# Attention by tokens: each head's 128 stationary queries in two column halves of 64

### Which function is being tuned?

```python
q = (x @ Wq + bq).reshape(b, n, H, HD)          # k and v alike
scores = jnp.einsum('bqhd,bkhd->bhqk', q, k) / jnp.sqrt(HD)
scores = scores + mask                          # -1e9 where adj is 0
attn = softmax(scores, axis=-1)
out = jnp.einsum('bhqk,bkhd->bqhd', attn, v).reshape(b, n, d)
x = layernorm(x + out @ Wo + bo)                # second layer: layernorm(x + out)
```

### What does the change do?

`attend_tokens` and `last_attention` call a new helper, which makes two matmuls where one was: queries 0 to 63 of a head go to the output partitions 0 to 63, queries 64 to 127 to the partitions 64 to 127. Both stream the same 64 value columns. The order of heads, the banks, the waits and the signals are the same.

```diff
+            def head_tokens(bank, a, b, h):
+                cols = slice(h * HD, (h + 1) * HD)
+                for t in range(2):
+                    queries = by_head(prob_t[b][:], a, b)[:, h % 2, h // 2, 2 * t:2 * t + 2].rearrange("p n q -> p (n q)")
+                    last = pe.matmul(ring[bank][t * HD:(t + 1) * HD, cols], queries, v_of(a, b)[:, cols],
+                                     start=True, stop=True)
+                return last
...
                 for h in range(i * NC, (i + 1) * NC):
-                    cols = slice(h * HD, (h + 1) * HD)
-                    last = pe.matmul(ring[HALF_ATTENTION[i]][:, cols],
-                                     by_head(prob_t[QB - 1][:], LAST, QB - 1)[:, h % 2, h // 2].rearrange("p n q -> p (n q)"),
-                                     v_of(LAST, QB - 1)[:, cols], start=True, stop=True)
+                    last = head_tokens(HALF_ATTENTION[i], LAST, QB - 1, h)
...
-                for c in range(NC):
-                    for e in range(2):
-                        h = 2 * c + e
-                        cols = slice(h * HD, (h + 1) * HD)
-                        last = pe.matmul(ring[att_bank(a, b)][:, cols],
-                                         by_head(prob_t[b][:], a, b)[:, e, c].rearrange("p n q -> p (n q)"),
-                                         v_of(a, b)[:, cols], start=True, stop=True)
+                for h in range(H):
+                    last = head_tokens(att_bank(a, b), a, b, h)
```

### Where does the old version spend its time?

How to read it: one execution, slowest core, us unless ns; L and a number is a source line. 1 busy time by engine, 2 the same in 40 slices (tenths; PEclk the granted TensorE clock), 3 DMA queues, 4 the chain that set the end, 5 groups by cost and what they waited for, 6 DMA issues and landing times.

```text
span 419.4 us, 7329 instructions; the slowest of 8 cores (411.0 to 419.4 us)
## 1 busy us (share of the span) xinstructions
PE 403.7 (96%) x2426; PEld 343.5 (82%) x2426; DVE 256.9 (61%) x901; ACT 201.3 (48%) x644; POOL 170.5 (41%) x163
## 2 busy tenths in 40 slices
PE   7999699999999999999999999999999999799995
PEld 6887488888889888898888888889888888688894
DVE  3619950576915678164795759518972994776342
ACT  3755833491335904269442781428642962731100
POOL 2003760653635556264074388423531451142210
PEclk9999889999999999999999999999999999776876
DMA  8978845122585235794527745573559246584503
GB/s 200 304 211 239 129 135 152 52 51 67 149 200 140 52 90 152 190 265 127 132 62 176 186 113 125 152 205 92 127 114 255 76 112 151 149 225 90 138 12 138
DMA packets 53462, 60.14 MB, mean 143 GB/s; under 512 B 6272, under 2 KB 37760, under 8 KB 53376
## 3 DMA queue, kind: packets, MB, share of 16 engines
q1 hardware_dynamic: 52320, 58.36, 54.7%
q10 hardware_dynamic: 1104, 1.31, 0.9%
HBM read 27.93 MB, written 15.73 MB: 104 GB/s over the span
## 4 chain that ended last, share of the span: by engine, by line
PE 67%; issue 9%; SPq 8%; DVE 7%; DMA 4%; POOL 2%; ACT 1%; POOLq 0%; DVEq 0%
PE ring L515 32%; PE ring L524 24%; PE ring L551 4%; PE ring L562 4%; DMA x_raw<-x_feat 3%; SPq L370 2%; DVE prob L932 2%; PE ring L595 2%; ACT prob L776 1%; SPq L362 1%; POOL norm L1188 1%; DVE x_turned L912 1%; DVE w_lo_o L867 1%; DVE xt_hi L890 1%; SPq L467 1%
## 5 line engine op out<-in xcount | busy, mean ns | idle before, releaser
L776 ACT ACTIVATE prob<-prob,neg_max 128x128 f32<-128x128 f32 x256 | 99.0, 392 | 16.2 <-DVE neg_max L932 16.2
L1180 POOL TENSOR_TENSOR prob<-prob,inv_sum 128x512 f32<-128x512 f32 x64 | 67.5, 1080 | 63.9 <-DVE inv_sum L940 63.9
L932 DVE CUSTOM_DVE_ANT_0 prob<-ring,mask 128x128 f32<-128x128 f32 x256 | 55.2, 285 | 36.8 <-PE ring L551 29.4
L756 ACT ACTIVATE k_full<-ring,bk_col 128x512 f32<-128x512 f32 x32 | 38.0, 1216 | 70.2 <-PE ring L515 70.2
L1170 POOL TENSOR_TENSOR xt_lo<-x_raw,xt_hi 128x512 fp32r<-128x512 f32 x29 | 40.1, 1391 | 76.6 <-DVE xt_hi L890 76.6
L890 DVE CAST xt_hi<-x_raw 128x512 fp32r<-128x512 f32 x29 | 23.3, 818 | 59.8 <-DMA x_raw<-x_feat 59.2
L524 PE MATMUL ring<-w_hi_v,xt_hi 128*128 128x512 f32 x124 | 51.7, 417 | 1.0 <-DVE neg_max L932 1.0
L1188 POOL TENSOR_TENSOR norm<-norm,minus_half 128x1 f32<-128x1 f32 x32 | 19.8, 617 | 78.1 <-DVE norm L1006 70.0
L524 PE MATMUL ring<-w_lo_v,xt_hi 128*128 128x512 f32 x124 | 50.1, 404 | 0.0
L524 PE MATMUL ring<-w_hi_v,xt_lo 128*128 128x512 f32 x124 | 50.0, 403 | 0.0
L515 PE MATMUL ring<-xt_hi,w_hi_q 128*128 128x512 f32 x128 | 49.8, 389 | 0.0
(11 more groups left out here) (108 smaller groups left out, 721.5 us busy)
## 6 DMA issues: line engine op xcount, KB each, us to landing
prob_t<-prob SPq DMA_DIRECT2D x64, 128.0 KB, 2.7
x_raw<-x_feat SPq DMA_DIRECT2D x30, 256.0 KB, 4.9
prob_t<-prob_t SPq DMA_DIRECT2D x60, 128.0 KB, 2.7
x_res<-x_tok SPq DMA_DIRECT2D x28, 256.0 KB, 5.4
x_feat<-x_turned SPq DMA_DIRECT2D x64, 64.0 KB, 2.2
x_tok<-x_res SPq DMA_DIRECT2D x16, 256.0 KB, 2.7
out<-x_res SPq DMA_DIRECT2D x10, 256.0 KB, 3.1
prob<-w_q SPq DMA_DIRECT2D x2, 512.0 KB, 8.0
```

Source lines behind the costliest of these rows:

```text
L756: act.activation(key_columns(m), key_bank_view(s, m), ACT.Identity, bias=bk_col[layer_of(s)][:, m:m + 1]).then_inc(k_set, 1)
L776: last = act.activation(prob[b][:, i, n, :], prob[b][:, i, n, :], ACT.Exp, bias=neg_max[b][:, i, n:n + 1], scale=-1.0, accum_out=row_sum[b ...
L932: last = dve.tensor_tensor_reduce(prob[b][:, i, n, :], score_bank(b, i)[:, n, :], mask[layer][:], -SCALE, BIG, ALU.add, ALU.min, neg_max[b ...
L1180: pool.tensor_tensor(prob[b][:, i], prob[b][:, i], inv_sum[b][:, i, :].unsqueeze(2).to_broadcast([P, NC, NODES]), ALU.mult).then_inc(norm_ ...
```

### How fast was the old version?

| | |
|---|---|
| time, median of 3 runs | 422.07 us (421.36 to 424.03) |
| the profiled execution, its own time | 421.23 us |
| its span on the slowest core | 419.4 us |
| spans of the 8 cores | 411.0 to 419.4 us |
| PE busy | 403.7 us (96%) |
| PEld busy (weight loads, beside PE) | 343.5 us (82%) |
| DVE busy | 256.9 us (61%) |
| mean granted TensorE clock, that core | 0.953 |

### Did it help?

The kernel now needs 4.1% less time.

The changed kernel takes 404.92 us (median of 5 runs), the kernel before 421.36 us (median of 5 runs beside it). The ratio is 0.959, with a 95% interval from 0.956 to 0.962: 4.1% faster. The ratio leaves out one of the five runs of the changed kernel, of 423.97 us, in which one die ran at a lower granted clock. In the profiled executions the mean span of the eight cores fell from 416.4 to 400.4 us, and the slowest from 419.4 to 403.1 us.

What follows compares the result with a forecast made beforehand. The prediction took TensorE to bound the last step. Seven graphs at 1.8 us each give 12.6 us, of which about 12 are kept: 422 - 12 = 410 us, with a range of 403 to 426 us.

Steps and rivals of the forecast that it cites:

- TensorE bounds the last step, and what it saves comes off the end.: Last step: TensorE waits once, 3.0 us, then runs unbroken from 335 us; savings shorten the end if probabilities arrive early enough.
- The load of 128 queries that lie 8 floats apart sets the 0.24 us from one matmul record to the next, not the array's clock.: Attention by tokens: the strided weight load, not column streaming or clock, sets 0.24 us per record, about 27 us in all.
- A pair of halves takes about 0.13 us, a graph about 2.0 us, seven graphs 12.6 us less.: Attention by tokens: halves load and stream together, so 16 pairs take about 2.0 us instead of 3.8; 7 x 1.8 = 12.6.
- The other side: Attention loads stay serial on one shared path, doubled records add 4.5 us: 426.5 us; slower by over 1% had chance 0.20.
- The clock may fall less with shorter stretches, which is not counted.: TensorE's granted clock in the last step: it may fall less with shorter stretches; no size was given or counted.
- Shorter stretches as the reason for the clock: Last step: the reason offered for the granted clock possibly falling less, with no size given.
- 12 of the 12.6 us are kept, since a wait may take a part.: Last step: a wait for probabilities or for DVE may take part of the 12.6 us; about 12 stay.

### Why was the prediction right, and what it left out?

The kernel went from 421.36 to 404.92 us, ratio 0.959. The main cause is that the two column halves of the array load and stream at the same time, where a strided load across the whole width had set the pace: attention for one graph takes 2.0 us instead of 3.6 to 3.8, and that is 12.0 of the 19.6 us that TensorE saved on the slowest core. With the very same loads and matmuls ordered so that one half works after the other, a graph took 3.3 to 3.6 us, attention gave back 3.4 us instead of 12.0, and the kernel took 411.16 us. The second cause is the granted clock, which no longer falls behind attention: 7.5 us on the slowest core, and some 5 us in the mean of the eight. It doesn't hang on the halves working at the same time, since with one half after the other it gave back as much (7.7 us on the slowest core).

- *TensorE bounds the last step, and what it saves comes off the end.* Right. The stretches of TensorE from the first attention by tokens to the end of the span fell from 57.5 to 37.9 us, with no wait in between before or after.
- *The load of 128 queries that lie 8 floats apart sets the 0.24 us from one matmul record to the next, not the array's clock.* Right, and argued before only from the step being the same at a granted clock of 0.50 and 1.00. (The stretch of 7.64 us that stood for 1.00 ran at 0.89 in the mean, at 1.00 for its first part; its step was 0.231 us from start to start, against 0.236 at 0.50.) With the stride alone taken away, whole loads stepped at 0.109 us at 1.00 and 0.211 us at 0.50, and the kernel took 406.69 us. The Trainium skill, "SBUF — State Buffer", section "Door 1: The DMA port swizzle", says that reads within one 16-byte line run at full bandwidth and that each crossing to a new line pays. The measured steps agree: 8 floats are 32 bytes apart, and cost 0.24 us where successive floats cost 0.109 at a clock of 1.00. No other stride was run, so where the cost begins is not shown here.
- *A pair of halves takes about 0.13 us, a graph about 2.0 us, seven graphs 12.6 us less.* Right: 0.125 us for a pair, 2.0 us for a graph, and 12.0 us in the seven graphs. The 0.6 us between are there because a graph before took 3.6 to 3.8 us from start to start, and 3.8 was reckoned for all. Each half on its own steps at 0.12 us, so the doubled records cost next to nothing. The Trainium skill, "TensorEngine Tiling (Array Packing)", section "Key Properties", states that different tiles can load weights and multiply in parallel. The traces agree, for column halves and for strided loads that read the same 128 partitions.
- *The other side: loads of both halves share one path and the time is 422 to 426.5 us.* It did not come about. Two strided halves step at 0.062 us together, half of what one does alone.
- *The clock may fall less with shorter stretches, which is not counted.* This is the term that the sum was missing. On the core that was slowest before, it was worth 7.5 us: the value projections and the untouched attention of one graph fell from 26.1 to 18.6 us, because they run at a granted clock of 0.96 to 1.00 and no longer start at 0.50. Over the eight cores it comes to some 5 us, if each saved the same 12.0 us in attention. The price could be read before (projections behind an attention stretch had run at means of 0.51 to 0.77), but not whether the change would bring it back. That 410 us came out only 5 us too high is in part chance: on the slowest core 7.5 us from the clock were left out of the sum, and 3.3 us of a later start, which nothing in the sum stood for, went the other way.
- *Shorter stretches as the reason for the clock.* That part was wrong. With the halves one after the other, an attention stretch of two graphs took 6.5 us, nearly the 7.4 us of before, and left the clock at 1.00 on all eight cores; before, it had fallen on all eight. What differs there from before is that twice as many matmuls, of half the width, run in nearly the same time. With the halves in only three of seven graphs (413.83 us), the clock fell to 0.50 again behind whole-width stretches. Whole loads without the stride don't settle it: a stretch of 3.5 us of them left the clock at 1.00, but behind the wait ahead of attention it stayed at 0.50 for 7 to 10 us on seven of eight cores, against 3 to 4 us with the halves. Which property of the stretch the clock answers to was not isolated.
- *12 of the 12.6 us are kept, since a wait may take a part.* No wait came up on TensorE. But on the slowest core attention began 3.3 us later than on the slowest before (365.16 against 361.91 us), ahead of all changed code. Core 4, compared with itself, gained 19.3 us; the slowest core of each, 16.3; the mean of the eight, 16.1. The starts differ from core to core by 6.6 us before and 5.5 after, and why was not looked into.

### What carries over to other kernels?

When short matmuls step at a fixed time whatever the granted clock, look at the stride of the stationary operand: either lay it out in successive elements, or split it into column halves whose outputs go to different partitions and alternate between them. Alternate head by head; all of one half before the other gives most of the attention's gain away (3.4 us left of 12.0). And price what comes behind such a stretch as well: here more than a third of the 19.6 us that TensorE saved on the slowest core was in code that nobody touched. And look at more than one core: before the change the same stretch of code took 51.5 to 57.5 us on them, with the clock at 0.50 for 17 to 28 us of it.

### What was not expected of the hardware?

- In these runs two strided loads that read the same 128 partitions don't slow each other. One column half alone steps at 0.12 us, both together at 0.062, and two successive-float halves at 0.031.
- Matmuls that come later in the program started before the last of the earlier ones, where half of the later ones go to the other column half: with the halves one after the other, three records of the next graph's attention started between 378.10 and 378.37 us, and the last record of the graph ahead at 378.46.
- Whole-width strided attention of two graphs (7.4 us) ended with the clock at 0.50 on all eight cores; a stretch of 6.5 us made of half-width matmuls, one half at a time, ended with it at 1.00 on all eight. In that kernel this was worth more than what attention itself gained: a single graph's attention took 3.6 us as before, but the projections behind it and behind the next two graphs took 2.9 and 3.1 us instead of 4.4 and 5.2.
- With attention at 1.0 us for a graph the bound moves in part off TensorE to the arrival of the turned probabilities: 5.2 us of waiting, and 403.38 us in a single run, against 404.92.
